# Attention on one core: in ten of sixteen turns VectorE takes four of the 66 exponential tiles by a polynomial, and their weighted sums move 26 tiles later

## The chip, the core and the metric

The kernel runs on one core of a Trainium2 chip. The metric is the device time of one execution in microseconds (us); lower is better. The engines named are TensorE (PE, with its weight loads as PEld), VectorE (DVE), ScalarE (ACT), GpSimd (POOL) and SyncE (SP, which only starts transfers here).

## What is computed

The reference runs two transformer layers over `x` of shape (2, 2048, 256). Layer 0 is linear attention with a gated feed-forward part and a feed-forward part rounded to FP4. Layer 1 is softmax attention with 16 heads of width 16 and then a routed feed-forward part, in which a descent over the scores picks 256 tokens of each sequence for the heavy branch. The change touches only the softmax attention of layer 1:

```python
B, N, C = x.shape          # 2, 2048, 256
H = 16
D = C // H                 # 16
...
scale = D ** (-0.5)
attn = jnp.einsum('bhqd,bhkd->bhqk', q, k) * scale
attn = jax.nn.softmax(attn, axis=-1)
out = jnp.einsum('bhqk,bhkd->bhqd', attn, v)
```

## The kernel before, around the change

`phase_attend` (from line 1408) takes the 2 x 16 heads in 16 **turns**, two heads (h = 0, 1) to a turn. A turn has 128 **units** `(h, kt, qc)`: the 128 keys of tile kt (16 of them) against 512 queries (4 groups qc). Units are put two by two into 66 **slots**, four of which hold one unit only (slots 8, 24, 41 and 57), so that 66 divides by the number of score banks (`BANKS_` = 3) and of exponential buffers (`HELD` = 6). Slots 0 to 32 belong to h = 0, slots 33 to 65 to h = 1.

- TensorE, `scores(i, s)`: up to two bf16 matmuls (line 1570) write slot s of turn i into the PSUM bank `s_sc`, number s % 3. It first waits until the slot three before has been read out of that bank.
- ScalarE, `turn(i)`: one exponential (line 1539) from the bank into the SBUF buffer `s_e`, number s % 6, slot after slot.
- TensorE, `weigh(i, g)`: for one (h, kt), four f32 matmuls (line 1582; the profile has two records for each, so a block of four is x8) add the values weighted by the exponentials into `s_ob`, one for each head of the pair. Each of the four uses 32 columns of the array.
- Per head, VectorE's `head(i, h)` copies the finished `s_ob` to `s_o` (line 1694), TensorE turns it back with four transposes (line 1589, `turn_out`), and VectorE divides by the sums (lines 1700 and 1704).

The order on TensorE is written out in `turn`: at step s it issues the scores of slot s + 3, then each `weigh` whose last unit lies in slot s. `turn_out(i - 1, 1)` comes at s = 3, behind that step's weigh, and `turn_out(i, 0)` at s = 35. Each engine runs its instructions in the order written, and waits on semaphores: `scores_ready`, `exp_done`, `weighed`, `o_copied`, `o_turned`, `o_kept`.

On VectorE a turn is `head(i, 0)`, then `head(i, 1)`; in turns 1 to 6 the routing's small operations stand between them, and `scale_rows` and `apply_factors` (lines 1865 to 1876) follow the second head of turns 8 and 9. `head(i, 1)` ends only after the transposes that TensorE issues at step 3 of the next turn. In turns 7 to 15, TensorE's and ScalarE's code of a turn holds nothing but attention.

Of the kernel before, what the change touches and what calls it, by code (L numbers as in the profile page):

```python
# [1405 lines left out]


def phase_attend(nc, T, S_, NT):
# [22 lines left out]
    ready_at = {g: max(place_of[h, kt, qc][0] for qc in range(QC)) for g, (h, kt) in enumerate(groups)}  # L1431
    last_group = [max(g for g, (h, kt) in enumerate(groups) if min(place_of[h, kt, qc][0] for qc in range(QC)) <= s) for s in range(n_slots)]
    last_slot = [ready_at[(h + 1) * KT - 1] for h in range(2)]
    TB = NT // 2
    N = TB * P
    log_k = math.log(FETCH)
    assert TB == 16
    with ExitStack() as c:
# [8 lines left out]
        names = dict(scores_ready=n_slots, exp_done=n_slots, weighed=len(groups), o_copied=2, o_turned=2, o_kept=2, v_ready=2)  # L1447
        S = {n: Uses(sem(n), k) for n, k in names.items()}
# [78 lines left out]
        @blk.scalar  # L1527
        def _(act):
            S["exp_done"].give(act)
            def turn(i):  # L1530
                for s, us in enumerate(slots):
                    n = 512 * len(us)
                    act.wait_ge(S["scores_ready"].sem, S["scores_ready"].now(i, s + 1))

# [20 lines left out]
            with act.Fori(KEY_TURN + 1, TURNS_) as i:  # L1555
                turn(i)

        @blk.tensor
        def _(pe):
            for n in ("scores_ready", "weighed", "o_turned"):  # L1560
                S[n].give(pe)
            pe.wait_ge(setup, NSET)

            def scores(i, s):

                pe.wait_ge(S["exp_done"].sem, S["exp_done"].now(i, s - BANKS_ + 1)) if s >= BANKS_ else pe.wait_ge(S["exp_done"].sem, S["exp_done"].before(i, n_slots + s - BANKS_ + 1))
# [6 lines left out]
            def weigh(i, g):
                h, kt = groups[g]
                pe.wait_ge(S["exp_done"].sem, S["exp_done"].now(i, ready_at[g] + 1))
                if kt == 0:
# [94 lines left out]
            with pe.Fori(SLOT_TURN + 1, TURNS_ - 1) as i:  # L1671
                turn(i)
            turn(TURNS_ - 1, more=False)
            turn_out(TURNS_ - 1, 1)

        @blk.vector
        def _(dve):
            for n in ("o_copied", "o_kept", "v_ready"):
                S[n].give(dve)
# [10 lines left out]
            def head(i, h):  # L1690
# [418 lines left out]
```

## Time and profile before

| | us |
|---|---|
| median of 3 runs | 2285.38 |
| lowest, highest | 2284.51, 2286.91 |
| the profiled execution: its own time | 2286.34 |
| its span in the trace | 2284.6 |

A core runs many stages; the attention of layer 1 lies between about 1176 and 2206 us from the span's start. A row of the timeline merges neighbouring instructions of one line; its second number reaches from the first start to the last end. In brackets stands the idle time before it and what ended it. Ends of matmuls are modelled, so the distance between two starts says more than a duration. A row of a stretch has its bounds and length, then the busy time of PE, PEld, DVE, ACT and POOL with the number of instructions, then the granted TensorE clock (1.00 is 2.4 GHz, 0.50 is 1.2 GHz), the share of the DMA engines and GB/s. A row of a group has its busy time, the mean ns of one, and behind the bar the engine's idle time before the group and what ended most of it.

### The profile page before, as it was taken

The page shows a single profiled execution, that of the slowest core. Times are in us where ns is not written, and L with a number is a line of the kernel's source. Part 1 is how long each engine was busy: PE and PEld are TensorE (multiplying, and loading weights), DVE is VectorE, ACT ScalarE, POOL GpSimd, SP SyncE. Part 2 cuts the span into 40 slices and gives each one's busy share as a digit, 9 for nine tenths or more (in the row PEclk, how much of TensorE's full clock was granted, in tenths as well). Part 3 has the DMA queues.
Part 4 walks back from the last instruction along what each step waited for, and adds up shares of the span by engine and source line. Part 5 has one row for each costly group of instructions (what it writes and reads, how often), then busy time and mean ns, then how long its engine had stood idle before and what let it go on. Part 6 is the DMA issues. An engine that isn't in the chain of part 4 may idle for free. (4 is left out here: it accounts for less than half of the span.)

```text
span 2284.6 us, 32023 instructions
## 1 busy us (share of the span) xinstructions
PE 2030.1 (89%) x10143; PEld 866.2 (38%) x10143; DVE 960.4 (42%) x2275; ACT 1399.7 (61%) x1965; POOL 320.2 (14%) x358
## 2 busy tenths in 40 slices
PE   2896998898898896767669999999999999999998
PEld 1454565565565563334322222222222222222237
DVE  8566686786776774766511333123000000000002
ACT  2332332332322321455559999999999999999972
POOL 5110131231231231333410000000100000000000
PEclk9897999999999998999869999999999999999999
DMA  6200000000000000022231100110111001110004
GB/s 191 65 0 1 1 0 0 0 0 0 0 0 0 0 0 7 28 91 86 93 102 29 29 19 25 29 29 20 43 29 28 28 14 28 28 28 23 19 1 157
DMA packets 59205, 72.50 MB, mean 32 GB/s; under 512 B 12814, under 2 KB 50616, under 8 KB 59128
## 3 DMA queue, kind: packets, MB, share of 16 engines
q1 hardware_dynamic: 52728, 67.55, 9.7%
q10 hardware_dynamic: 5824, 2.38, 0.4%
q0 software_dynamic: 576, 1.57, 0.2%
q8 instruction: 45, 0.74, 0.1%
q14 instruction: 32, 0.26, 0.0%
HBM read 45.38 MB, written 26.08 MB: 31 GB/s over the span
## 5 line engine op out<-in xcount | busy, mean ns | idle before, releaser
L1539 ACT ACTIVATE s_e<-s_sc 128x1024 f32<-128x1024 f32 (+1 forms) x1056 | 980.4, 1002 | 53.6 <-PE s_sc L1570 46.0
L1570 PE MATMUL s_sc<-s_q,s_k 99*128 99x512 bf16 x2048 | 536.7, 383 | 21.0 <-DMA s_q<-softmax_shift 19.1
L1582 PE MATMUL s_ob<-s_e,s_v 128*32 128x512 f32 x4096 | 547.2, 606 | 0.1
L1570 PEld LDWEIGHTS s_sc<-s_q,s_k 99*128 99x128 bf16 x2048 | 158.5, 98 | 529.8 <-ACT s_e L1539 392.6
L1694 DVE COPY s_o<-s_ob 128x512 f32<-128x512 f32 x32 | 22.1, 692 | 671.9 <-PE s_ob L1582 671.9
L1582 PEld LDWEIGHTS s_ob<-s_e,s_v 128*32 128x32 f32 x4096 | 80.6, 108 | 218.3 <-ACT s_e L1539 130.3
L730 ACT ACTIVATE m_th<-m_mm,t_bg 128x512 f32<-128x512 f32 (+1 forms) x48 | 33.0, 687 | 143.9 <-PE m_mm L654 143.9
L720 ACT ACTIVATE m_tf<-m_mm 128x352 f32<-128x352 f32 x64 | 29.7, 464 | 129.3 <-PE m_mm L621 129.2
L645 PE MATMUL m_out<-t_wdq,m_hqT 128*128 128x256 f32 (+1 forms) x384 | 97.2, 396 | 1.1 <-ACT m_hqT L677 1.1
L660 PE MATMUL m_out<-t_wd,m_hT 128*128 128x256 f32 (+1 forms) x384 | 94.5, 388 | 0.0
L621 PE MATMUL m_mm<-t_wgq,m_xqT 128*128 128x352 f32 x256 | 90.6, 477 | 3.9 <-DVEq L845 3.9
L1053 PE MATMUL p_qk<-t_wqkv,p_xT 128*128 128x512 f32 x128 | 73.5, 703 | 22.0 <-ACT p_xT L1097 22.0
L654 PE MATMUL m_mm<-m_x1T,t_wg 128*128 128x512 f32 (+1 forms) x192 | 91.3, 598 | 0.0
L654 PE MATMUL m_mm<-m_x1T,t_wu 128*128 128x512 f32 (+1 forms) x192 | 90.2, 592 | 0.0
L677 ACT COPY m_hqT<-m_tp 128x512 f32<-128x512 f32 x64 | 24.3, 434 | 103.2 <-PE m_tp L639 103.2
L621 PE MATMUL m_mm<-t_wuq,m_xqT 128*128 128x352 f32 x256 | 87.1, 463 | 0.0
L645 PEld LDWEIGHTS m_out<-t_wdq,m_hqT 128*128 128x128 f32 (+1 forms) x384 | 72.3, 197 | 24.5 <-issue 12.2
L660 PEld LDWEIGHTS m_out<-t_wd,m_hT 128*128 128x128 f32 (+1 forms) x384 | 69.3, 189 | 23.8 <-issue 15.3
L820 DVE TENSOR_TENSOR m_hf<-m_tf,m_uf 128x352 f32<-128x352 f32 x64 | 44.5, 704 | 68.6 <-ACT m_uf L721 65.5
L639 PE MATMUL m_tp<-t_ident,m_hq 128*128 128x128 f32 x192 | 31.8, 310 | 43.7 <-DVE m_hq L120 43.7
L1944 POOL DMA_INDIRECT x_rows<-o_routed,t_slot_row x4 | 4.1, 1019 | 470.7 <-DVE o_routed L2012 470.7
L475 PE MATMUL a_mm<-t_wqkv,a_xT 128*128 128x512 f32 x136 | 66.1, 609 | 0.0
(312 smaller groups left out, 2568.1 us busy)
## 6 DMA issues: line engine op xcount, KB each, us to landing
qk_parts<-p_partsT SPq DMA_DIRECT2D x48, 256.0 KB, 3.0
s_q<-qk_parts SPq DMA_DIRECT2D x192, 64.0 KB
s_k<-qk_parts SPq DMA_DIRECT2D x192, 64.0 KB
t_x<-in_L_attn_x SPq DMA_DIRECT2D x8, 512.0 KB, 3.8
xn_rows<-p_xn SPq DMA_DIRECT2D x8, 512.0 KB, 3.0
x_rows<-t_x SPq DMA_DIRECT2D x8, 512.0 KB, 4.3
t_v<-x_rows SPq DMA_DIRECT2D x8, 512.0 KB, 7.4
out<-t_v SPq DMA_DIRECT2D x16, 256.0 KB, 2.3
```

Of the source, the lines that this page charges most:

```text
L475: last = pe.matmul(mm[t % 2][:, :], xT[:, t, ch, :], T["wqkv"][:, ch, C:3 * C], start=ch == 0, stop=ch == CC - 1)
L621: last = pe.matmul(b[j][:, 0:HALF], xqT[:, t % 2, ch, :], wt[:, ch, half * HALF:(half + 1) * HALF], start=ch == 0, stop=ch == CC - 1)
L639: last = pe.transpose(b[0:rows, m % 4, :], hq[:, r0:r0 + rows], T["ident"][:, :])
L645: last = pe.matmul(b[:, 0:C], hqT[0:rows, m, :], T["wdq"][0:rows, m, :], start=m == 0, stop=m == len(FB) - 1)
L654: last = pe.matmul(b[j][0:rows, :], wt[:, ch, r0:r0 + rows], x1T[:, ch, :], start=ch == 0, stop=ch == CC - 1)
L660: last = pe.matmul(b[:, 0:C], hT[0:rows, m, n * P:(n + 1) * P], T["wd"][0:rows, m, :], start=m == 0, stop=m == len(GB) - 1)
L730: act.activation(th[0:rows, n % 2, :], pair[pk][0][0:rows, :], ACT.Silu, bias=T["bg"][0:rows, n:n + 1])
L820: dve.tensor_tensor(hf[:, half * HALF:(half + 1) * HALF], tf[:, half, :], uf[:, half, :], ALU.mult).then_inc(S["f_gated"].sem, 1)
L1053: last = pe.matmul(qkb[t % 2][:, :], xT[:, t % G, ch, :], T["wqkv1"][:, ch, 0:2 * C], start=ch == 0, stop=ch == CC - 1)
L1539: act.activation(ex_of(s)[:, 0:n], sc[s % BANKS_][:, 0:n], ACT.Exp, scale=D ** -0.5).then_inc(S["exp_done"].sem, 1)
L1570: last = pe.matmul(sc[s % BANKS_][:, j * 512:(j + 1) * 512], ks[h][:, kt * P:(kt + 1) * P], qs[h][:, qc * 512:(qc + 1) * 512], start=True, ...
L1582: last = pe.matmul(ob[h][32 * qc:32 * qc + 32, :], vh[h][:, kt, :], ex_of(s)[:, j * 512:(j + 1) * 512], start=kt == 0, stop=kt == KT - 1)
```

## The change

In turns 0 and 7 to 15, slots 4 and 7 (units kt 2, qc 0 and 1, and kt 3, qc 2 and 3, of h = 0) and slots 37 and 40 (the same of h = 1) are skipped by ScalarE. VectorE's new `exponentials(i, h)` reads the two slots of a head out of the bank (both lie in bank 1) and computes the exponentials in nine further operations over 2048 columns. It is called before `head(i, h)`. The other four units of kt 2 and 3 (slots 5 and 6) form one weigh at step 5 (38 for h = 1); the four from VectorE form one that comes behind the weigh of step 30 (63). TensorE waits for VectorE's read (`scores_taken`) where the slot before in the same bank is one of the skipped, and for `vector_exp` ahead of the moved weigh. `passed_over` lets ScalarE's semaphore count the skipped slots.

```diff
+    plain = [([(h, kt, qc) for qc in range(QC)], ready_at[g], False) for g, (h, kt) in enumerate(groups)]
+    shared, taken_slots = [], []
+    for h in range(2):
+        mine = plain[h * KT:(h + 1) * KT]
+        here = [([(h, 3, 0), (h, 3, 1), (h, 2, 2), (h, 2, 3)], ready_at[h * KT + 2], False)]
+        later = [([(h, 2, 0), (h, 2, 1), (h, 3, 2), (h, 3, 3)], last_slot[h] - 2, True)]
+        rest = mine[0:2] + here + mine[4:]
+        where = max(k for k, (_, when, _) in enumerate(rest) if when <= later[0][1]) + 1
+        shared += rest[:where] + later + rest[where:]
+        taken_slots.append((place_of[h, 2, 0][0], place_of[h, 3, 2][0]))
...
+        vy, vt, vf = (sb(n, [P, 2 * PER_SLOT * 512]) for n in ("vy", "vt", "vf"))
...
-            def turn(i):
+            def turn(i, bundles=plain, skipped=()):
+                passed_over = 0
                 for s, us in enumerate(slots):
+                    if s in skipped:
+                        passed_over += 1
+                        continue
...
-            def scores(i, s):
+            def scores(i, s, skipped=()):
 
-                pe.wait_ge(S["exp_done"].sem, S["exp_done"].now(i, s - BANKS_ + 1)) if s >= BANKS_ else pe.wait_ge(S["exp_done"].sem, S["exp_done"].before(i, n_slots + s - BANKS_ + 1))
+                if s - BANKS_ in skipped:
+                    pe.wait_ge(S["scores_taken"].sem, S["scores_taken"].now(shared_turn(i), skipped.index(s - BANKS_) + 1))
...
+                if from_vector:
+                    pe.wait_ge(S["vector_exp"].sem, S["vector_exp"].now(shared_turn(i), h + 1))
+                else:
+                    pe.wait_ge(S["exp_done"].sem, S["exp_done"].now(i, max(place_of[u][0] for u in us) + 1))
...
+            def exponentials(i, h):
+                earlier = [k for k, (_, _, from_vector) in enumerate(shared) if from_vector][h - 1]
+                for j, s in enumerate(taken_slots[h]):
+                    dve.wait_ge(S["scores_ready"].sem, S["scores_ready"].now(i, s + 1))
...
+                    dve.tensor_scalar(vy[:, j * 1024:(j + 1) * 1024], sc[s % BANKS_][:, :], LOG2E * D ** -0.5, -126.0, ALU.mult, ALU.max).then_inc(S["scores_taken"].sem, 1)
+                dve.wait_ge(S["scores_taken"].sem, S["scores_taken"].now(max(0, i - SLOT_TURN), 2 * h + 2))
+                dve.tensor_scalar(vt[:, :], vy[:, :], ROUND, None, ALU.add).then_inc(o.sem, o.one())
+                dve.wait_ge(o.sem, o.n)
+                dve.scalar_tensor_tensor(vf[:, :], vt[:, :], ROUND, vy[:, :], ALU.subtract, ALU.subtract).then_inc(o.sem, o.one())
+                dve.wait_ge(o.sem, o.n)
+                dve.tensor_scalar(vt[:, :].bitcast(U32), vt[:, :].bitcast(U32), 23, None, ALU.logical_shift_left).then_inc(o.sem, o.one())
+                dve.tensor_scalar(vy[:, :], vf[:, :], EXP_POLY[5], EXP_POLY[4], ALU.mult, ALU.add).then_inc(o.sem, o.one())
+                dve.wait_ge(o.sem, o.n)
+                dve.tensor_tensor(vy[:, :], vy[:, :], vf[:, :], ALU.mult).then_inc(o.sem, o.one())
+                for k in (3, 2, 1):
+                    dve.wait_ge(o.sem, o.n)
+                    dve.scalar_tensor_tensor(vy[:, :], vy[:, :], EXP_POLY[k], vf[:, :], ALU.add, ALU.mult).then_inc(o.sem, o.one())
+                dve.wait_ge(o.sem, o.n)
+                dve.scalar_tensor_tensor(vy[:, :], vy[:, :], EXP_POLY[0], vt[:, :], ALU.add, ALU.mult).then_inc(S["vector_exp"].sem, 1)
...
+                if i == 0 or i > SLOT_TURN:
+                    exponentials(i, 0)
                 head(i, 0)
...
+                if i == 0 or i > SLOT_TURN:
+                    exponentials(i, 1)
                 head(i, 1)
```

What stands on TensorE in a turn of the loop from step 3 to step 10, before (the slot's bank is the number behind `s_sc`, its buffer that behind `s_e`; the first row is the end of step 3, the next two are the scores of slots 7 and 8):

```order
L1589 MATMUL s_ob1<-t_ident,s_o1 128x128 x4
L1570 MATMUL s_sc1<-s_q0,s_k0 128x512 x2
L1570 MATMUL s_sc2<-s_q0,s_k0 128x512
L1582 MATMUL s_ob0<-s_e4,s_v0 32x512 x2
L1582 MATMUL s_ob0<-s_e5,s_v0 32x512 x2
L1570 MATMUL s_sc0<-s_q0,s_k0 128x512 x2
L1570 MATMUL s_sc1<-s_q0,s_k0 128x512 x2
L1582 MATMUL s_ob0<-s_e0,s_v0 32x512 x2
L1582 MATMUL s_ob0<-s_e1,s_v0 32x512 x2
L1570 MATMUL s_sc2<-s_q0,s_k0 128x512 x2
L1570 MATMUL s_sc0<-s_q0,s_k0 128x512 x2
L1570 MATMUL s_sc1<-s_q0,s_k0 128x512 x2
```

The same place on TensorE after the change:

```order
L1634 MATMUL s_ob1<-t_ident,s_o1 128x128 x4
L1610 MATMUL s_sc1<-s_q0,s_k0 128x512 x2
L1610 MATMUL s_sc2<-s_q0,s_k0 128x512
L1627 MATMUL s_ob0<-s_e0,s_v0 32x512 x2
L1627 MATMUL s_ob0<-s_e5,s_v0 32x512 x2
L1610 MATMUL s_sc0<-s_q0,s_k0 128x512 x2
L1610 MATMUL s_sc1<-s_q0,s_k0 128x512 x2
L1610 MATMUL s_sc2<-s_q0,s_k0 128x512 x2
L1610 MATMUL s_sc0<-s_q0,s_k0 128x512 x2
L1610 MATMUL s_sc1<-s_q0,s_k0 128x512 x2
```

The weigh between the scores of slots 10 and 11 has gone, so that the scores of slots 9 to 13 follow each other. It stands at step 30, behind that step's own weigh, where there was one block and now are two:

```order
L1610 MATMUL s_sc0<-s_q1,s_k1 128x512 x2
L1627 MATMUL s_ob0<-s_e5,s_v0 32x512 x2
L1627 MATMUL s_ob0<-s_e0,s_v0 32x512 x2
L1627 MATMUL s_ob0<-s_vy,s_v0 32x512 x4
L1610 MATMUL s_sc1<-s_q1,s_k1 128x512 x2
```

On VectorE, from the second head of one turn to the first of the next, the rows before are these four operations and again these four with number 0:

```order
L1694 COPY s_o1<-s_ob1 128x512
L1688 COPY s_v1<-t_v 128x16x16
L1700 RECIPROCAL s_rden<-s_ob1 128x16
L1704 TENSOR_TENSOR t_x<-s_ob1,s_rden 128x4x4x16
L1694 COPY s_o0<-s_ob0 128x512
```

After the change, at the same place:

```order
L1739 COPY s_o1<-s_ob1 128x512
L1733 COPY s_v1<-t_v 128x16x16
L1745 RECIPROCAL s_rden<-s_ob1 128x16
L1749 TENSOR_TENSOR t_x<-s_ob1,s_rden 128x4x4x16
L1759 TENSOR_SCALAR s_vy<-s_sc1 128x1024 x2
L1761 TENSOR_SCALAR s_vt<-s_vy 128x2048
L1763 SCALAR_TENSOR_TENSOR s_vf<-s_vt,s_vy 128x2048
L1765 TENSOR_SCALAR s_vt<-s_vt 128x2048
L1766 TENSOR_SCALAR s_vy<-s_vf 128x2048
L1768 TENSOR_TENSOR s_vy<-s_vy,s_vf 128x2048
L1771 SCALAR_TENSOR_TENSOR s_vy<-s_vy,s_vf 128x2048 x3
L1773 SCALAR_TENSOR_TENSOR s_vy<-s_vy,s_vt 128x2048
```

The two reads of the bank stand behind the division of the head before, and ahead of the next head's copy.

## Rows read from the trace of the kernel before

**Rows 1.** Stretch of one turn: busy time by engine and granted clock.

```profile
1856.24:1920.06 63.82, 63.82 (x393) 15.87 (x392) 3.15 (x8) 61.25 (x67) 0.00 (x0) 1.00 0.09 25
```

**Rows 2.** Costliest groups on the page: ScalarE's exponentials (busy, mean | idle, releaser).

```profile
L1539 ACT ACTIVATE s_e<-s_sc 128x1024 f32<-128x1024 f32 (+1 forms) x1056 | 980.4, 1002 | 53.6 <-PE s_sc L1570 46.0
```

**Rows 3.** Timeline of TensorE, first half of turn 11: start, length, line.

```profile
1890.93 1.06 PE L1582 MATMUL s_ob<-s_e,s_v 128*32 128x512 f32 x8
1891.93 0.66 PE L1589 MATMUL s_ob<-t_ident,s_o 128*128 128x128 f32 x4
1892.42 0.81 PE L1570 MATMUL s_sc<-s_q,s_k 99*128 99x512 bf16 x3
1893.16 1.06 PE L1582 MATMUL s_ob<-s_e,s_v 128*32 128x512 f32 x8
1894.16 1.04 PE L1570 MATMUL s_sc<-s_q,s_k 99*128 99x512 bf16 x4
...
1896.13 1.47 PE L1570 MATMUL s_sc<-s_q,s_k 99*128 99x512 bf16 x6
1897.53 1.06 PE L1582 MATMUL s_ob<-s_e,s_v 128*32 128x512 f32 x8
...
1916.96 1.06 PE L1582 MATMUL s_ob<-s_e,s_v 128*32 128x512 f32 x8
```

**Rows 4.** Timeline of TensorE, second half of the same turn.

```profile
1922.78 0.60 PE L1570 MATMUL s_sc<-s_q,s_k 99*128 99x512 bf16 x2
1923.30 1.07 PE L1582 MATMUL s_ob<-s_e,s_v 128*32 128x512 f32 x8
1924.30 0.82 PE L1570 MATMUL s_sc<-s_q,s_k 99*128 99x512 bf16 x3
```

**Rows 5.** Timeline of ScalarE at the first place.

```profile
1893.06 1.51 ACT L1539 ACTIVATE s_e<-s_sc 128x1024 f32<-128x1024 f32 x2 [0.51 <-PE s_sc L1570]
1894.80 1.94 ACT L1539 ACTIVATE s_e<-s_sc 128x1024 f32<-128x1024 f32 x2 [0.24 <-PE s_sc L1570]
```

**Rows 6.** Timeline of VectorE at both places: the divisions of the two heads.

```profile
1892.91 0.42 DVE L1704 TENSOR_TENSOR t_x<-s_ob,s_rden 128x256 f32<-128x256 f32 x1
...
1923.27 0.42 DVE L1704 TENSOR_TENSOR t_x<-s_ob,s_rden 128x256 f32<-128x256 f32 x1
```

**Rows 7.** Groups of VectorE by form, other stages too.

```profile
L1694 DVE COPY s_o<-s_ob 128x512 f32<-128x512 f32 x32 | 22.1, 692 | 671.9 <-PE s_ob L1582 671.9
L112 DVE TENSOR_SCALAR m_qm<-m_qm 128x1024 f32<-128x1024 f32 x8 | 5.6, 694 | 0.3
L116 DVE TENSOR_TENSOR m_qy<-m_qy,m_qm 128x1024 f32<-128x1024 f32 x8 | 9.8, 1224 | 0.3
L813 DVE SCALAR_TENSOR_TENSOR m_qpT<-m_eq,m_rq 128x512 f32<-128x512 f32 x16 | 11.1, 692 | 38.7 <-ACT m_rq L713 38.7
L868 DVE TENSOR_TENSOR m_hT<-m_tu,m_th 128x512 f32<-128x512 f32 x40 | 38.1, 968 | 5.4 <-DVE m_mixed L874 3.5 <-ACT m_tu L732 1.3
```

**Rows 8.** Timeline of VectorE, after the second head of turns 8 and 9.

```profile
1765.28 0.42 DVE L1704 TENSOR_TENSOR t_x<-s_ob,s_rden 128x256 f32<-128x256 f32 x1
...
1767.47 0.17 DVE L1871 TENSOR_SCALAR r_row_squares<-r_row_squares 128x4 f32<-128x4 f32 x1
...
1829.43 1.13 DVE L1876 TENSOR_SCALAR t_gathered<-t_gathered,r_row_factor 128x256 f32<-128x256 f32 x4
```

**Rows 9.** Timeline of TensorE around two of its waits.

```profile
934.22 1.53 PE L1058 MATMUL p_vz<-t_wqkv,p_xT 128*128 128x384 f32 x4 [2.54 <-ACT t_v L1108]
...
1501.13 0.60 PE L1570 MATMUL s_sc<-s_q,s_k 99*128 99x512 bf16 x2 [1.57 <-ACT s_e L1539]
...
1502.83 1.93 PE L1582 MATMUL s_ob<-s_e,s_v 128*32 128x512 f32 x8
```

**Rows 10.** Stretches around those two waits, columns as in rows 1.

```profile
930.00:935.00 5.00, 2.46 (x7) 0.92 (x6) 3.54 (x8) 4.04 (x6) 1.00 (x2) 1.00 0.00 0
...
1502.00:1506.00 4.00, 3.95 (x14) 0.75 (x14) 0.00 (x0) 2.98 (x4) 0.00 (x0) 0.57 0.18 52
```

More of the change, by code:

```diff
@@ L1403 @@
 DESCENT_TURNS, LEVEL_TURN, KEY_TURN, SLOT_TURN = (1, 2, 3), 4, 5, 6
+LOG2E = 1.4426950408889634
+ROUND = 1.5 * 2.0 ** 23 + 127.0
+EXP_POLY = (1.0000000716539006, -0.6931469670377182, 0.24022119726231153, -0.055507133174920245, 0.009675541244333858, -0.0013276457825541423)
 STEPS_IN_HALF = 8
@@ L1431, in phase_attend, with weighed_by, used_last @@
     ready_at = {g: max(place_of[h, kt, qc][0] for qc in range(QC)) for g, (h, kt) in enumerate(groups)}
-    last_group = [max(g for g, (h, kt) in enumerate(groups) if min(place_of[h, kt, qc][0] for qc in range(QC)) <= s) for s in range(n_slots)]
     last_slot = [ready_at[(h + 1) * KT - 1] for h in range(2)]
+    plain = [([(h, kt, qc) for qc in range(QC)], ready_at[g], False) for g, (h, kt) in enumerate(groups)]
[8 more added lines that the diff above has]
+        taken_slots.append((place_of[h, 2, 0][0], place_of[h, 3, 2][0]))
+        assert [place_of[u] for u in later[0][0]] == [(s, j) for s in taken_slots[h] for j in range(2)] and taken_slots[h][1] == taken_slots[h][0] + 3
+    on_vector = [s for pair in taken_slots for s in pair]
+    def weighed_by(bundles, s):
+        return max(k for k, (us, _, _) in enumerate(bundles) if any(place_of[u][0] == s for u in us))
+    def used_last(s, skipped):
+        k = s - HELD
+        while k in skipped:
+            k -= HELD
+        return k
     TB = NT // 2
@@ L1446, in phase_attend @@
         ob = [c.enter_context(nc.psum_tensor(f"s_ob{k}", [P, 512], F32)) for k in range(2)]
[L1447 removed]
+        names = dict(scores_ready=n_slots, exp_done=n_slots, weighed=len(groups), o_copied=2, o_turned=2, o_kept=2, v_ready=2, scores_taken=4, vector_exp=2)
         S = {n: Uses(sem(n), k) for n, k in names.items()}
@@ L1554, in _ @@
             act.activation(e[:, :, :], key[:, :, :], ACT.Exp).then_inc(R["exp_key_ready"], 1)
-            with act.Fori(KEY_TURN + 1, TURNS_) as i:
+            with act.Fori(KEY_TURN + 1, SLOT_TURN + 1) as i:
                 turn(i)
+            with act.Fori(SLOT_TURN + 1, TURNS_) as i:
+                turn(i, shared, on_vector)
         @blk.tensor
@@ L1562, in _ @@
             pe.wait_ge(setup, NSET)
-            def scores(i, s):
-                pe.wait_ge(S["exp_done"].sem, S["exp_done"].now(i, s - BANKS_ + 1)) if s >= BANKS_ else pe.wait_ge(S["exp_done"].sem, S["exp_done"].before(i, n_slots + s - BANKS_ + 1))
+            shared_turn = lambda i: 0 if isinstance(i, int) and i == 0 else i - SLOT_TURN
+            def scores(i, s, skipped=()):
+                if s - BANKS_ in skipped:
+                    pe.wait_ge(S["scores_taken"].sem, S["scores_taken"].now(shared_turn(i), skipped.index(s - BANKS_) + 1))
+                else:
+                    pe.wait_ge(S["exp_done"].sem, S["exp_done"].now(i, s - BANKS_ + 1)) if s >= BANKS_ else pe.wait_ge(S["exp_done"].sem, S["exp_done"].before(i, n_slots + s - BANKS_ + 1))
                 for j, (h, kt, qc) in enumerate(slots[s]):
@@ L1571, in scores, with weigh @@
                 last.then_inc(S["scores_ready"].sem, 1)
[L1573 to L1576, printed above, removed]
+            def weigh(i, k, bundles, skipped):
+                us, _, from_vector = bundles[k]
+                h = us[0][0]
+                if from_vector:
+                    pe.wait_ge(S["vector_exp"].sem, S["vector_exp"].now(shared_turn(i), h + 1))
+                else:
+                    pe.wait_ge(S["exp_done"].sem, S["exp_done"].now(i, max(place_of[u][0] for u in us) + 1))
+                if k % KT == 0:
                     pe.wait_ge(S["v_ready"].sem, S["v_ready"].now(i, h + 1))
                     pe.wait_ge(S["o_kept"].sem, S["o_kept"].before(i, h + 1))
-                for qc in range(QC):
+                for _, kt, qc in us:
                     s, j = place_of[h, kt, qc]
-                    last = pe.matmul(ob[h][32 * qc:32 * qc + 32, :], vh[h][:, kt, :], ex_of(s)[:, j * 512:(j + 1) * 512], start=kt == 0, stop=kt == KT - 1)
+                    src = vy[:, skipped.index(s) % 2 * 1024 + j * 512:skipped.index(s) % 2 * 1024 + (j + 1) * 512] if from_vector else ex_of(s)[:, j * 512:(j + 1) * 512]
+                    last = pe.matmul(ob[h][32 * qc:32 * qc + 32, :], vh[h][:, kt, :], src, start=k % KT == 0, stop=k % KT == KT - 1)
                 last.then_inc(S["weighed"].sem, 1)
@@ L1590, in turn_out, with turn @@
                 last.then_inc(S["o_turned"].sem, 1)
-            def turn(i, first=False, more=True, routing=None):
+            def turn(i, first=False, more=True, routing=None, bundles=plain, skipped=()):
                 for s in range(n_slots):
                     if s + BANKS_ < n_slots:
-                        scores(i, s + BANKS_)
+                        scores(i, s + BANKS_, skipped)
                     elif more:
@@ L1601, in turn @@
                         pe.wait_ge(R["vector_step"], steps_read[0])
-                    for g in range(len(groups)):
-                        if ready_at[g] == s:
-                            weigh(i, g)
+                    for k, (_, when, _) in enumerate(bundles):
+                        if when == s:
+                            weigh(i, k, bundles, skipped)
                     if s == 3 and not first:
@@ L1664, in _ @@
             pe.wait_ge(R["constants"], 1)
-            turn(0, first=True)
+            turn(0, first=True, bundles=shared, skipped=on_vector)
             for i in DESCENT_TURNS:
@@ L1671, in _ @@
             with pe.Fori(SLOT_TURN + 1, TURNS_ - 1) as i:
-                turn(i)
-            turn(TURNS_ - 1, more=False)
+                turn(i, bundles=shared, skipped=on_vector)
+            turn(TURNS_ - 1, more=False, bundles=shared, skipped=on_vector)
             turn_out(TURNS_ - 1, 1)
@@ L1677, in _ @@
         def _(dve):
-            for n in ("o_copied", "o_kept", "v_ready"):
+            for n in ("o_copied", "o_kept", "v_ready", "scores_taken", "vector_exp"):
                 S[n].give(dve)
```

16 lines of the change are left out of this document (11 added, 5 removed).

## The prediction, as it was made before the changed kernel ran

> **What bounds the kernel now.** The page's shares are no help here: in one turn of the attention TensorE is busy for all of 63.82 us and ScalarE for 61.25 us [rows 1], and each looks like the bound. Two further views separate them.
>
> The first is the distance between TensorE's starts. The first half of a turn has, after the transposes, a score block of three matmuls that lasts from 1892.42 to 1893.16 and one of six from 1896.13 to 1897.53: 0.74 and 1.40 us, so 0.22 us a matmul and about 0.1 us for each change from score to weigh. A weigh block takes 1.00 us (1890.93 to 1891.93, 1893.16 to 1894.16) [rows 3]. The second half has the same: two matmuls in 0.52 us, a weigh in 1.00 us [rows 4]. The reader is to see that nothing in these distances gives way. Had TensorE waited for ScalarE, its blocks would be stretched where ScalarE is behind and close up where ScalarE is idle. At 1893.06 and 1894.80 ScalarE had just been idle for 0.51 and 0.24 us, so that every exponential TensorE could need was finished, and the blocks beside those times are as long as everywhere else.
>
> The second is ScalarE's own pace. From 1894.80 two full tiles run back to back in 1.94 us; less the 1.02 us of the second (the first's end is the second's start, less some overlap), one starts 0.92 us after the other. A full tile followed by a short one gives the same: 1.51 - 0.59 = 0.92 [rows 5]. A turn has 62 full and 4 short tiles: 62 x 0.92 + 4 x 0.59 is at most 59.4 us, against 63.8. So ScalarE has over 4 us to spare in each turn. Most of it hides in gaps too short for the trace to show between records that overlap; what it does show ends on TensorE's scores in 46.0 of 53.6 us [rows 2]. TensorE sets the time, and ScalarE follows. Taking tiles from ScalarE buys nothing by itself; what TensorE must now wait for is the whole question.
>
> **The change, part by part.**
>
> *ScalarE's four tiles* (3.7 us a turn, 37 us in ten turns) come off an engine that waits. Gain: nothing.
>
> *TensorE's order.* The matmuls are the same ones. One weigh in each half moves from step 7 to step 30, where it joins another, so one change in each direction goes. The fixed part of a change was 0.1 us; I take 0.2 us for the pair, 20 times: a gain of 4 us.
>
> *VectorE's read of the bank* is an operation that the trace doesn't have: f32, one source in PSUM, 1024 columns. A copy of 512 columns out of PSUM takes 692 ns. From SBUF, a tensor-scalar operation does 1024 columns in 694 ns and a two-source one in 1224 ns [rows 7]. The bounds are thus 0.69 us (as from SBUF) and 1.38 us (twice the copy). I take 1.23 us: 692 ns for 512 columns is the pace of the slow form (L813 has it too), and 512 more columns cost that form some 0.53 us. The Trainium skill, "VectorE: DVE Perf Modes", "Why PSUM operands drop a tier", says that an f32 operand in PSUM runs at one element a cycle, since PSUM has a single read port there. By it the read is the slow form; without it, at 0.69 us, the sum below would be 10 us lower.
>
> *The wait for that read, first half.* TensorE's scores of slot 7 need bank 1, in which slot 4 lies. Before, they start at 1892.42, right behind the transposes [rows 3]. VectorE can't read slot 4 sooner than the division of the head before, which needs these same transposes, and ends at 1892.91 + 0.42 = 1893.33 [rows 6]. The read ends at 1893.3 + 1.23, and slot 7 starts at 1894.55 in place of 1892.42: 2.1 us in which TensorE stands still, with everything else of the turn queued behind. Scores of slot 4 had been ready for microseconds; it is VectorE's place in its own order that is late.
>
> *The same, second half.* Slot 40 needs slot 37. The transposes stand at step 35, and two score matmuls and a weigh come between them and slot 40, which starts at 1924.30 [rows 4]. The division ends at 1923.69 [rows 6], the read at 1924.9: a wait of 0.6 us.
>
> The second read of each half (slot 7, slot 40) ends about 1.9 us after its scores began, while TensorE is in the weigh of step 5 or 38 and the two matmuls of slot 9: no wait.
>
> *The gap where the weigh was.* The scores of slots 9 to 13 now stand in a row. Count from the start of the weigh at step 5: slot 9's first matmul starts at 1.0, its second 0.22 later, and ends 0.38 after that; ScalarE takes slot 9 from 1.63 to 2.65. Slot 12, in the same bank, would start at 1.0 + 6 x 0.22 = 2.3 and waits until 2.7: 0.4 us. Slot 13 needs slot 10, which ScalarE ends 0.92 later, at 3.6, while TensorE would be there at 3.1: 0.5 us. Together 0.9 us in each half, 20 times: here for once ScalarE is the slower, since the weigh that gave it time has gone. Behind step 10 TensorE's pace rules again.
>
> *The polynomial.* In nine operations of 2048 columns three are tensor-scalar from SBUF (0.694 + 0.53 = 1.23 us each) and six have two sources (1.224 + 1.07 = 2.29 us each) [rows 7]: 17.4 us, 17.7 with gaps. The second read ends near 1896.4, so the result is there at 1914.1. The moved weigh follows that of step 30, which starts at 1916.96 before [rows 3], and at about 1918.9 after the waits; the moved one begins at 1919.8. That leaves 5.7 us to spare, and some 5 us in the second half. It is hidden, and so is the head's copy behind it.
>
> *Routing.* In turn 9 the row sums stand between the division and the read: they end at 1767.64, the division at 1765.70 [rows 8], so 1.9 us more. In turn 10 the four scalings end at 1830.56, against about 1829.5 for the division before them: 1.05 us more. Together 3 us. In turn 0 no transposes precede slot 4, so the 2.1 us are not there.
>
> *The clock.* A wait of 1.57 us at 1501.13 (and a short one behind it) was followed by a fall: 0.57 of full speed in the 4 us from 1502, that is mostly 1.2 GHz, and the next weigh takes 1.93 us as shown for 1.06. A wait of 2.54 us at 934.22 left the clock at 1.00 [rows 9, 10]. The new wait of 2.1 us (3 to 4 us in turns 9 and 10) lies between. At 0.57 of 4 us, 1.7 us of full-speed work are lost in one fall; a part of it lies under the 0.9 us in which ScalarE is the slower, so I take 1.3 us, and a fall in five of the nine turns: 6.5 us, with bounds of nothing and 9 x 1.7 = 15 us.
>
> **Sum.** A late turn: 2.1 + 0.9 - 0.2 + 0.6 + 0.9 - 0.2 = 4.1 us; nine of them 36.9. Turn 0: 4.1 - 2.1 = 2.0. Routing 3.0. Clock 6.5. In all +48.4 us. The profiled execution took 2286.3 us in all, so 2334.7; it lies 1 us above the median of 2285.38, and on that scale the forecast is **2334 us**.
>
> **Rivals.**
> - *ScalarE is the bound after all.* For it speaks that most of TensorE's weight loads are put down to waits for `s_e`. Against it stand the equal distances. 40 tiles x 0.92 = 36.8 us less: 2249 us. It decides if TensorE's blocks shorten wherever ScalarE is ahead. [...] Chance 0.04.
> - *The wait for VectorE's read is hidden* (the read is short, or TensorE has other slack): what remains is 0.9 us in 20 halves less 4 us: +14, 2300 us. It needs VectorE to have read slot 4 some 2 us sooner than its order allows. Chance 0.06. That nothing at all changes, with ScalarE never in the way either, I give 0.03 (-4 us, 2281).
> - *The polynomial comes too late.* A two-source operation of 512 columns took 968 ns in another stage, 1.4 times the 692 [rows 7]; with 1.4 on all nine the chain is 24.4 us and 1 us late in both halves: +20 us, 2355. From 5.7 us more on, each further us costs 20. Chance 0.08.
> - *The clock falls in every late turn:* +9 us, 2343; inside the forecast.
>
> **How the numbers follow.** The forecast has 0.79 of the chance. Its own bounds: 10 us less with the short read, 6.5 less without falls, 9 more with falls in every turn, 3 more with the long read: 2317 to 2346. The rivals reach further on both sides; with the hidden wait partly in and the late polynomial in, 2305 to 2355 leaves out under 2 in 10. A difference of 0.2% (4.6 us) is about what a measurement of this kernel tells from none. Faster 0.05, within 0.2% 0.03, slower 0.92.
>
> **What would show it.** In the changed profile: a wait of TensorE of about 2.1 us on VectorE's read ahead of slot 7's scores, and of 0.6 us ahead of slot 40's; two short ones on ScalarE ahead of slots 12 and 13; reads of 1.23 us; no wait ahead of the moved weigh, and its block of x16 in about 1.9 us; late turns of some 68 us; falls of the clock behind some of the long waits. The prediction is wrong if slot 7 starts right behind the transposes, if the distances between TensorE's blocks shrink with ScalarE's lighter load, or if the moved weigh waits.

## Result and the profile after

| | before | after |
|---|---|---|
| median | 2285.73 | 2331.1 |
| lowest, highest (4 runs each) | 2284.51, 2286.91 | 2328.37, 2331.56 |
| the profiled execution's own time | 2286.34 | 2331.51 |
| its span | 2284.6 | 2329.8 |

After by before is 1.0196, 95% interval 1.0178 to 1.0214: slower by 2.0%. Forecast were 2334 us, 2305 to 2355. The kernel before, run again beside each of the experiments below, took about 2278 us in some executions and about 2286 us in others, on one and the same chip too, and its median there is the one or the other.

First the page. The groups of scores and of exponentials read (busy, mean | idle before, releaser):

```profile
L1572 ACT ACTIVATE s_e<-s_sc 128x1024 f32<-128x1024 f32 (+1 forms) x1016 | 941.3, 1007 | 138.0 <-PE s_sc L1610 126.5
L1610 PE MATMUL s_sc<-s_q,s_k 99*128 99x512 bf16 x2048 | 543.9, 385 | 56.8 <-DVE s_vy L1759 25.6
```

ScalarE has 40 exponentials fewer (1016, not 1056) and 39 us less to do, and its idle time on TensorE's scores grew from 46.0 [rows 2] to 126.5 us. It doesn't pull the end forward; it waits longer. The waits of TensorE in the attention (us in total, times, longest):

```profile
PE s_sc L1610 <- DVE s_vy L1759: 25.6, 19, 3.9
...
PE s_sc L1610 <- ACT s_e L1572: 12.1, 38, 1.6
```

Nineteen waits are on VectorE's read (ten turns, two halves, less turn 0's first). Of the 38 on ScalarE the longest, 1.57 us in turn 5, was there before; the others are short. A late turn that no fall of the clock touches, turn 13, answers to [rows 1]; its columns are those:

```profile
2050.53:2118.38 67.85, 64.27 (x393) 15.86 (x392) 42.55 (x31) 57.37 (x63) 0.00 (x0) 1.00 0.08 24
```

67.85 us in place of 63.82, that is 4.03 more; the matmuls are as many (393), so it is 4 us of standing still. TensorE's timeline of this turn answers to [rows 3, 4]; two places of turns 5 and 9 come first, by their time:

```profile
1503.63 0.60 PE L1610 MATMUL s_sc<-s_q,s_k 99*128 99x512 bf16 x2 [1.57 <-ACT s_e L1572]
...
1777.79 1.46 PE L1610 MATMUL s_sc<-s_q,s_k 99*128 99x512 bf16 x3 [3.90 <-DVE s_vy L1759]
1779.18 1.94 PE L1627 MATMUL s_ob<-s_e,s_v 128*32 128x512 f32 x8
...
2054.33 0.66 PE L1634 MATMUL s_ob<-t_ident,s_o 128*128 128x128 f32 x4
2056.93 0.82 PE L1610 MATMUL s_sc<-s_q,s_k 99*128 99x512 bf16 x3 [1.94 <-DVE s_vy L1759]
2057.68 1.06 PE L1627 MATMUL s_ob<-s_e,s_v 128*32 128x512 f32 x8
2058.68 1.47 PE L1610 MATMUL s_sc<-s_q,s_k 99*128 99x512 bf16 x6
2060.40 0.60 PE L1610 MATMUL s_sc<-s_q,s_k 99*128 99x512 bf16 x2 [0.26 <-ACT s_e L1572]
2061.31 0.61 PE L1610 MATMUL s_sc<-s_q,s_k 99*128 99x512 bf16 x2 [0.31 <-ACT s_e L1572]
2061.85 1.06 PE L1627 MATMUL s_ob<-s_e,s_v 128*32 128x512 f32 x8
...
2081.29 1.07 PE L1627 MATMUL s_ob<-s_e,s_v 128*32 128x512 f32 x8
2082.17 1.04 PE L1627 MATMUL s_ob<-s_vy,s_v 128*32 128x512 f32 x8
2083.14 1.04 PE L1610 MATMUL s_sc<-s_q,s_k 99*128 99x512 bf16 x4
...
2087.08 0.60 PE L1610 MATMUL s_sc<-s_q,s_k 99*128 99x512 bf16 x2
2087.52 0.60 PE L1634 MATMUL s_ob<-t_ident,s_o 128*128 128x128 f32 x4
...
2088.48 1.07 PE L1627 MATMUL s_ob<-s_e,s_v 128*32 128x512 f32 x8
2090.06 0.82 PE L1610 MATMUL s_sc<-s_q,s_k 99*128 99x512 bf16 x3 [0.51 <-DVE s_vy L1759]
```

Read it by starts. From the transposes to slot 7 it is 2.60 us (2054.33 to 2056.93) where it was 0.49: **2.10 us**. From the weigh to slot 40 it is 1.58 (2088.48 to 2090.06) where it was 1.00: **0.58**. The ten scores take from 2058.68 to 2061.85, 3.17 us. A run of four took 0.97 us before and one of six 1.40 [rows 3], so one score takes 0.215 us and what is left over, 0.11 us, is the change to the weigh; ten scores and a change are then 2.26 us: **0.91** is lost to banks that ScalarE still reads. The joined weigh takes from 2081.29 to 2083.14, 1.85 in place of 2 x 1.00, and with it one change less before it: **0.25** gained. The moved weigh starts 0.88 us behind its neighbour, with no wait.

VectorE's timeline of the same turn, and of turn 9 ahead of it, answers to [rows 6, 8]:

```profile
1774.23 0.42 DVE L1749 TENSOR_TENSOR t_x<-s_ob,s_rden 128x256 f32<-128x256 f32 x1
...
1776.43 0.17 DVE L1940 TENSOR_SCALAR r_row_squares<-r_row_squares 128x4 f32<-128x4 f32 x1
1776.51 1.23 DVE L1759 TENSOR_SCALAR s_vy<-s_sc 128x1024 f32<-128x1024 f32 x1
...
2055.32 0.42 DVE L1749 TENSOR_TENSOR t_x<-s_ob,s_rden 128x256 f32<-128x256 f32 x1
2055.66 1.21 DVE L1759 TENSOR_SCALAR s_vy<-s_sc 128x1024 f32<-128x1024 f32 x1
2057.57 1.22 DVE L1759 TENSOR_SCALAR s_vy<-s_sc 128x1024 f32<-128x1024 f32 x1 [0.70 <-PE s_sc L1610]
...
2074.12 2.29 DVE L1773 SCALAR_TENSOR_TENSOR s_vy<-s_vy,s_vt 128x2048 f32<-128x2048 f32 x1
...
2085.24 0.69 DVE L1739 COPY s_o<-s_ob 128x512 f32<-128x512 f32 x1 [8.83 <-PE s_ob L1627]
```

The first read ends at 2055.66 + 1.21 = 2056.87, and slot 7 starts at 2056.93. The polynomial begins at 2058.83 and ends at 2076.41, 5.8 us ahead of the weigh that needs it, and VectorE then waits 8.83 us for the head. VectorE's groups (mean ns of one behind the comma) answer to [rows 7]:

```profile
L1759 DVE TENSOR_SCALAR s_vy<-s_sc 128x1024 f32<-128x1024 f32 x40 | 48.8, 1220 | 21.7 <-PE s_sc L1610 21.7
...
L1763 DVE SCALAR_TENSOR_TENSOR s_vf<-s_vt,s_vy 128x2048 f32<-128x2048 f32 x20 | 45.8, 2292 | 0.7
```

The clock, in stretches of 10 us behind the waits of turns 9 to 12, and of turn 5 (answers to [rows 10]):

```profile
1775.00:1785.00 10.00, 6.90 (x25) 1.56 (x29) 8.64 (x13) 3.48 (x5) 1.06 (x1) 0.66 0.00 0
1847.00:1857.00 10.00, 8.38 (x32) 1.99 (x33) 8.73 (x9) 4.64 (x6) 0.00 (x0) 0.66 0.00 1
1919.00:1929.00 10.00, 9.69 (x52) 2.17 (x50) 9.78 (x7) 7.55 (x9) 0.00 (x0) 0.83 0.00 0
1987.00:1997.00 10.00, 8.94 (x42) 1.89 (x43) 8.74 (x7) 6.12 (x8) 0.00 (x0) 0.83 0.00 0
...
1502.00:1506.00 4.00, 2.12 (x16) 0.38 (x12) 0.89 (x2) 3.99 (x5) 0.00 (x0) 1.00 0.43 124
```

0.66 over 10 us is 6.8 us at 1.2 GHz, 0.83 is 3.4 us. The weigh at 1779.18 lasts 1.94 us for it.

**Where the 45.2 us are.** I set each half turn, from one `s_o` copy on VectorE to the next, against the same half before. The numbers are after less before:

| part | us |
|---|---|
| ahead of the attention | +0.6 |
| turn 0 (0.65 and 1.24) | +1.9 |
| turns 1 to 6: all the same, but turn 5 | -1.6 |
| turns 7 to 15, first halves 2.78, second 1.24, the last of all 0.91 | +35.9 |
| routing: turn 9 1.95, turn 10 1.05 | +3.0 |
| four falls of the clock: 1.94, 1.94, 1.25, 1.58 | +6.7 |
| behind the attention | -1.3 |

That is 45.2. Turn 5 has nothing of the change. Both kernels wait there 1.57 us for ScalarE's exponentials; before, the clock fell behind it [rows 9, 10], after, it did not.

### The profile page after: what moved, and what is told of

Its sections match the earlier page's. It is cut to its first block and busy times, and to the rows that moved or that the text cites. A ratio compares the mean times of both kernels' runs of the same rounds, so it can differ in the third digit from the quotient of the medians.

```text
span 2329.8 us, 32156 instructions
## 1 busy us (share of the span) xinstructions
PE 2040.0 (88%) x10143; PEld 867.1 (37%) x10143; DVE 1354.7 (58%) x2495; ACT 1360.7 (58%) x1925; POOL 320.5 (14%) x358
## 3 DMA queue, kind: packets, MB, share of 16 engines
q0 software_dynamic: 576, 1.57, 0.2%
## 5 line engine op out<-in xcount | busy, mean ns | idle before, releaser
L1572 ACT ACTIVATE s_e<-s_sc 128x1024 f32<-128x1024 f32 (+1 forms) x1016 | 941.3, 1007 | 138.0 <-PE s_sc L1610 126.5
L1610 PE MATMUL s_sc<-s_q,s_k 99*128 99x512 bf16 x2048 | 543.9, 385 | 56.8 <-DVE s_vy L1759 25.6
L1627 PE MATMUL s_ob<-s_e,s_v 128*32 128x512 f32 x3936 | 528.4, 609 | 0.0
L1771 DVE SCALAR_TENSOR_TENSOR s_vy<-s_vy,s_vf 128x2048 f32<-128x2048 f32 x60 | 137.5, 2292 | 2.0
```

The lines of the kernel that those rows point to most:

```text
L1771: dve.scalar_tensor_tensor(vy[:, :], vy[:, :], EXP_POLY[k], vf[:, :], ALU.add, ALU.mult).then_inc(o.sem, o.one())
```

## The experiments

The theory is the prediction's: TensorE waits for VectorE's reads and, where ten scores stand in a row, for ScalarE; neither ScalarE's load nor the polynomial counts. The rivals are that ScalarE is the bound, that the polynomial's work costs time, and that the new order of the weighs costs it and VectorE's read does not.

Ratios are to the kernel before, run beside the experiment on the same chip. Beside the ratio I read by how much each half turn of the profiled execution is longer or shorter than the same half before.

**1. ScalarE with half of the work.** The kernel before, each exponential on half its columns.

```diff
-act.activation(ex_of(s)[:, 0:n], sc[s % BANKS_][:, 0:n], ACT.Exp, ...)
+act.activation(ex_of(s)[:, 0:n // 2], sc[s % BANKS_][:, 0:n // 2], ACT.Exp, ...)
...
+for k in range(HELD):
+    dve.memset(ex[k][:, :], 1.0).then_inc(setup, 1)
```

> The kernel before, with each exponential on ScalarE over half of its columns only (the other halves of the buffers hold ones, so the output is not the reference's). Theory, TensorE sets the time: ScalarE's load of about 59 us a turn falls to about 37 us, and TensorE's blocks keep their lengths (0.97 and 1.00 us); time 2284 to 2287 us. Rival, ScalarE sets the time: sixteen turns lose a good part of 22 us each, down to TensorE's sum; the time falls by 36 us or more.

Measured: 2282.1 against 2278.68 us, ratio 1.0007 [0.9996, 1.0018]. In microseconds that is below the 2284 to 2287 expected, which were counted from 2285.7. The group of the exponentials on its page:

```profile
L1540 ACT ACTIVATE s_e<-s_sc 128x512 f32<-128x512 f32 (+1 forms) x1056 | 566.7, 583 | 455.4 <-PE s_sc L1571 455.1
```

414 us of ScalarE's work are gone (980.4 before, [rows 2]), and each of the half turns lasts as long as before to 0.02 us, but two. The last half is 0.3 shorter. In the first half of turn 5 ScalarE loads two tables of 1.28 us each between its exponentials, and TensorE waits; that half is 2.9 shorter, of which 1.6 is a fall of the clock that this execution didn't have and 1.3 a shorter wait. Against these stands the edit's own cost: VectorE fills the six buffers with ones first, and TensorE is idle for 22.63 us before its first scores, where it was 19.14. Outside these two places ScalarE is not the bound.

**2. The change without the polynomial.** The nine operations are left out, the two reads stay.

```diff
-dve.tensor_scalar(vt[:, :], vy[:, :], ROUND, None, ALU.add)...
...
-dve.scalar_tensor_tensor(vy[:, :], vy[:, :], EXP_POLY[0], vt[:, :], ALU.add, ALU.mult)...
+dve.sem_inc(S["vector_exp"].sem, 1)
```

> The changed kernel without the nine operations behind the two reads of each half; the weighed sums of the four units use the scaled scores themselves, so the output is not the reference's. Theory, the polynomial is hidden behind 26 steps: no change, 2329 to 2333 us. Rival, it is late or in TensorE's way: some 10 us or more less.

Measured: 2328.15 us, ratio 1.0219 [1.0192, 1.0245], which is no less than the 1.0196 of the changed kernel. Its undisturbed half turns are again 2.78 and 1.24 longer than before. Its falls of the clock lie in turns 7, 9 and 13, and not in 9 to 12. The 17.6 us on VectorE are hidden.

**3. The first read ahead of the division.** In `head`, slot 4 (37) is read between the copy and the wait for the transposes.

```diff
             def head(i, h):
+                head_copy(i, h)
...
+                if j < TURNS_ and (j == 0 or j > SLOT_TURN):
+                    read_scores(j, 1 - h, 0)
                 dve.wait_ge(S["o_turned"].sem, S["o_turned"].now(i, h + 1))
```

> The changed kernel with the first read of each half moved on VectorE to between the copy and the division of the head before. Theory, the place of the read is what TensorE waits for: the waits of 2.1 us (nine) and 0.6 us (ten) go, with the 3 us of the routing turns and the 6.7 us of the slower clock; 2331.1 - 19.0 - 5.8 - 3.0 - 6.7 = 2296.6, so 2295 to 2299 us. What remains over the kernel before is 20 times 0.66 us: the waits for banks of 0.9 us less 0.25 us for the change of tile shape saved. Rival, the read is slow wherever it stands (contention for the bank): 2315 us or more.

Measured: 2295.6 against 2278.68 us, ratio 1.0067 [1.0045, 1.0089]. VectorE, at the end of turn 12:

```profile
2025.80 1.23 DVE L1764 TENSOR_SCALAR s_vy<-s_sc 128x1024 f32<-128x1024 f32 x1
2029.35 0.26 DVE L1750 RECIPROCAL s_rden<-s_ob 128x16 f32<-128x16 f32 x1 [2.32 <-PE s_ob L1634]
```

The read is over at 2027.0, 1.6 us before the transposes even start, and TensorE doesn't wait for it. Each half of the ten turns is now 0.66 longer than before, but for the first halves of turns 9 and 10 and the last half of all (0.34): 2.1 and 0.6 us were the place of one instruction in VectorE's order. What remains is 0.91 - 0.25. Turn 9 keeps 3.3 and turn 10 keeps 1.2, since the second read still stands behind the routing's operations; that these 3.1 us would go too was expected wrongly. The time lies in the expected range partly by luck: the range was counted from 2285.7 us, and the kernel before took 7 us less here.

**4. The order alone.** The changed order on TensorE, but ScalarE takes all 66 tiles (the four into `vy`).

```diff
+if s in skipped:
...
+    act.activation(vy[:, at:at + n], sc[s % BANKS_][:, 0:n], ACT.Exp, ...)
...
-    exponentials(i, 0)
...
-    exponentials(i, 1)
```

> The changed kernel's order on TensorE with all 66 tiles on ScalarE, which writes the four taken tiles to the buffer of their own; nothing of them on VectorE. Theory, ScalarE's relief is worth nothing and the missing weigh costs 0.66 us net in each half: the same as the run with the read first, 2295 to 2300 us. Rival, VectorE's share is worth something where ScalarE sets the pace: this one is slower than the run with the read first by several us, up to 37.

Measured: 2291.94 against 2278.68 us, ratio 1.0053 [1.0037, 1.0069]. Each half of the ten turns is 0.66 us longer than before (the last 0.33), as in experiment 3, and turns 9 and 10 are no exception here, as no read stands behind the routing: that is 3.1 of the 3.7 us between the two. With four tiles more on ScalarE and none on VectorE, the half turns are the same: what ScalarE was relieved of was worth nothing. The 2295 to 2300 us expected were counted from 2285.7.

**5. The order alone, with quick exponentials at the gap.** Experiment 4 with the exponentials of slots 9, 10, 42 and 43 on half their columns.

```diff
+if skipped and s in (9, 10, 42, 43):
+    n //= 2
...
+for k in range(HELD):
+    dve.memset(ex[k][:, :], 1.0).then_inc(setup, 1)
```

> The run with the order alone, and in its ten turns the exponentials of slots 9, 10, 42 and 43 over half of their columns (ones or earlier values stand in the rest, so the output is not the reference's). Theory: the run of ten score matmuls waits for two full tiles of ScalarE through three banks; with 0.59 us in place of 1.02 both waits go and the saved change of tile shape is left, -0.25 us in each of 20 halves: 5 us below the kernel before, ratio 0.998. Rival: the ten take 3.2 us for a reason of TensorE's own; then the ratio stays at about 1.005, 12 us above.

Measured: 2284.79 against 2285.97 us, ratio 1.0001 [0.9989, 1.0012]. TensorE's first scores of the attention and its ten scores in turn 13, and below them the first scores in the kernel before:

```profile
1174.42 4.45 PE L1613 MATMUL s_sc<-s_q,s_k 99*128 99x512 bf16 x10 [22.83 <-DVE s_e L1732]
...
2049.19 2.39 PE L1613 MATMUL s_sc<-s_q,s_k 99*128 99x512 bf16 x10
2051.51 1.06 PE L1628 MATMUL s_ob<-s_e,s_v 128*32 128x512 f32 x8
```

```profile
1175.36 4.43 PE L1570 MATMUL s_sc<-s_q,s_k 99*128 99x512 bf16 x10 [19.14 <-DMA s_q<-softmax_shift]
```

The ten scores take 2.32 us in place of 3.17, and no wait stands in brackets. Each half of the ten turns is 0.19 shorter than before (the last of all 0.52). So 0.85 of the 0.91 us was ScalarE at slots 9 and 10, and without it the new order would be a small gain. The ratio doesn't show this gain of some 4 us (I had expected 0.998), since the edit has a cost of its own: VectorE fills six buffers with ones first, and TensorE is idle for 22.83 us before its first scores, not 19.14. The 3.7 us more there and the 4 us less in the half turns cancel.

**6. Experiment 3 with the remaining weigh one step later** (6 and 39), so that two runs of five and eight scores take the place of the ten.

```diff
-... ready_at[h * KT + 2], False)]
+... ready_at[h * KT + 2] + 1, False)]
```

> The run with the read first, and the weigh of the four units that stay with ScalarE at step 6 (39) instead of 5 (38), so that the scores stand 5 and 8 in a row. Theory: one wait for a bank of 0.4 us is left of two with 0.9 us; less the 0.25 us, +0.15 us in each of 20 halves: 3 us above the kernel before, 8 to 10 us below the run with the read first. Rival: the second read of VectorE, now wanted sooner, takes the place of the waits: no better than that run.

Measured: 2290.76 against 2286.07 us, ratio 1.0021 [1.0012, 1.0030]. TensorE, first half of a late turn:

```profile
1994.08 1.25 PE L1610 MATMUL s_sc<-s_q,s_k 99*128 99x512 bf16 x5
1995.26 1.07 PE L1627 MATMUL s_ob<-s_e,s_v 128*32 128x512 f32 x8
1996.26 1.47 PE L1610 MATMUL s_sc<-s_q,s_k 99*128 99x512 bf16 x6
1997.98 0.60 PE L1610 MATMUL s_sc<-s_q,s_k 99*128 99x512 bf16 x2 [0.25 <-ACT s_e L1572]
```

One short wait instead of two; a half turn costs 0.18 (1.24 or 2.78 in the change itself). Nine tenths of the slow-down are mended (0.21% is left of 1.96%). The medians are 4.7 us apart; the trace's attention is 7.4 us longer than before, and 3.7 of that lie in the first half of turn 9 and 1.2 in that of turn 10, since the second read still stands behind the routing's operations.

**7. The first read done twice.**

```diff
+if j == 0:
+    dve.tensor_scalar(vt[:, 0:1024], sc[s % BANKS_][:, :], LOG2E * D ** -0.5, -126.0, ALU.mult, ALU.max)...
...
```

> The changed kernel with the first read of each half done twice. Theory: each of the 19 waits grows by the 1.25 us of one more read, +24 us; with waits of 3.3 us the clock falls in nearly all of the nine late turns at 1.9 us each in place of 6.7 us in all, +11 us: 35 us above the changed kernel, ratio to the kernel before 1.035. If the clock does not follow the length of the wait, +24 us: 1.030. Rival, the waits are not for the read: no change, 1.020.

Measured: 2369.55 against 2286.07 us, ratio 1.0371 [1.0355, 1.0386], a little over the 1.035 expected. TensorE in turn 13:

```profile
2079.82 1.40 PE L1610 MATMUL s_sc<-s_q,s_k 99*128 99x512 bf16 x3 [3.20 <-DVE s_vy L1762]
...
2115.80 0.82 PE L1610 MATMUL s_sc<-s_q,s_k 99*128 99x512 bf16 x3 [1.77 <-DVE s_vy L1762]
```

The waits grow from 1.94 to 3.20 and from 0.51 to 1.77, each by 1.26 us: one read of 1.22 us and its distance. So whatever the read takes longer is on the path in full, in both halves. Beside that every late turn now has a fall of the clock, in one half or both: 17 us in all, where the changed kernel had 6.7.

**8. All weighs two by two** in the kernel before, which keeps every exponential longer and so has 11 buffers.

```diff
-PER_SLOT, BANKS_, HELD = 2, 3, 6
+PER_SLOT, BANKS_, HELD = 2, 3, 11
-                        if ready_at[g] == s:
+                        if ready_at[g | 1] == s:
```

> The kernel before with weighs two by two in all 16 turns (8 score matmuls, then 16 of the weigh) and 11 exponential buffers instead of 6. By a count of changes of tile shape alone: 16 x 0.25 us less in each turn, 64 us faster. By the banks: in steady state the last slot of a run of four needs the exponential of the first, so a period is 1.86 + 0.6 + 1.05 + 0.43 + 0.14 = 4.1 us against 3.93: some 2 us a turn more, 20 to 40 us slower. I expect the second.

Measured: 2336.95 against 2286.07 us, ratio 1.0223 [1.0207, 1.0239]: 51 us, more than the 20 to 40 I expected. TensorE:

```profile
1808.00 1.47 PE L1570 MATMUL s_sc<-s_q,s_k 99*128 99x512 bf16 x6
1809.72 0.60 PE L1570 MATMUL s_sc<-s_q,s_k 99*128 99x512 bf16 x2 [0.25 <-ACT s_e L1539]
1810.26 1.92 PE L1582 MATMUL s_ob<-s_e,s_v 128*32 128x512 f32 x16
1812.11 1.69 PE L1570 MATMUL s_sc<-s_q,s_k 99*128 99x512 bf16 x7
1813.73 1.92 PE L1582 MATMUL s_ob<-s_e,s_v 128*32 128x512 f32 x16
```

A pair (eight scores, two weighs) takes 4.11 us where two single ones of before take 3.93: the joined weigh saves 0.25, but eight scores in a row run into the three banks and lose 0.43. The run of seven, beside a slot of one unit, lasts 1.62 us and loses nothing. The rest comes from the pairs at the transposes, where a run of eight to ten stands (waits of 0.55, 0.33 and 0.31 us).

**9. Pairs only at the four slots of one unit** (8, 24, 41, 57), in the kernel before: the run of seven without the run of eight. To make these pairs, the weigh of slot 3 (36) goes one step later.

```diff
+    weigh_at = dict(ready_at)
+    for first in [s for s, z in enumerate(sizes) if z < PER_SLOT]:
+        weigh_at |= {g: first for g, s in ready_at.items() if first - 4 < s <= first}
+        weigh_at |= {g: first - 4 for g, s in ready_at.items() if s == first - 5}
-                        if ready_at[g] == s:
+                        if weigh_at[g] == s:
```

> The kernel before with two weighs joined only at the four slots of one unit (8, 24, 41, 57), so that each longer run of scores begins with a short tile, in all 16 turns; the weigh of step 3 at step 4 and of 36 at 37; 11 exponential buffers. By the rule found: a run that begins with a short tile (7 matmuls) has its fourth slot's bank free in time, since ScalarE ends the short tile 1.0 us after the run's start and the slot is wanted at 1.1; no waits, and 4 x 0.25 us less a turn: 16 us less, ratio 0.993. Rival: the waits for banks move behind the joined weighs and eat the gain: ratio 1.000 or more.

Measured: 2273.09 against 2279.02 us, ratio 0.9967 [0.9956, 0.9978]: **0.3% below the kernel before**, and each of its twelve runs (2275.34 us at most) below each of the 17 of that one (2277.01 at least). TensorE in turn 9, and one row of its weight loads:

```profile
1786.80 1.89 PE L1574 MATMUL s_sc<-s_q,s_k 99*128 99x512 bf16 x7
1787.59 0.11 PEld L1574 LDWEIGHTS s_sc<-s_q,s_k 99*128 99x128 bf16 x2 [0.46 <-ACT s_e L1543]
1788.62 1.92 PE L1586 MATMUL s_ob<-s_e,s_v 128*32 128x512 f32 x16
...
1802.27 1.76 PE L1574 MATMUL s_sc<-s_q,s_k 99*128 99x512 bf16 x7
1803.96 1.92 PE L1586 MATMUL s_ob<-s_e,s_v 128*32 128x512 f32 x16
```

The gain is half of what I expected, 0.24 and 0.20 us in the two halves of a late turn and not 0.50. The runs of seven last 1.82 us behind the transposes and 1.69 elsewhere, where 1.62 was the pace without a wait: 0.20 + 0.08 of two times 0.25 go again. The weight loads show where. Three scores from 1786.80 take until 1787.45 at 0.215 each, and the load for the next slot stands at 1787.59, 0.14 late; the last slot's stands at 1788.08, 0.06 more. Both rows name ScalarE, which empties the banks, as what ended the wait. So it is the banks again, with waits too short for the rows of the matmuls. No run has the eleven buffers alone, and the profiled execution began its attention 4.2 us earlier and took 2.9 us less behind it; I don't ascribe these two to the edit, whose part is the steps of the half turns.

## Why the prediction was right

- **What bounds.** TensorE, with ScalarE 4 us a turn behind it. Experiment 1 takes 414 us from ScalarE, and but for turn 5 and the last half no half turn changes; experiment 4 gives it the four tiles back for nothing.
- **The read.** Taken at 1.23 us between 0.69 and 1.38; measured 1220 ns. The Trainium skill, "VectorE: DVE Perf Modes", "Why PSUM operands drop a tier", caps an f32 operand in PSUM at the slowest mode, 1x. This trace agrees, with 1220 ns for 1024 f32 columns from PSUM against 694 from SBUF [rows 7]. In experiment 3, at another place, it takes 1.23 us too.
- **Its place.** 2.1 and 0.6 us forecast, 2.10 and 0.58 measured; experiment 3 takes both away by the order alone, experiment 7 adds one read to both.
- **The gap of the weigh.** 0.9 us forecast, 0.91 measured. For slots 12 and 13 it was 0.4 and 0.5; by the starts they are 0.43 late (2058.68 to 2060.40, less six scores) and 0.48 (2060.40 to 2061.31, less two), though the rows show only 0.26 and 0.31 as idle. Experiment 5 takes nearly all of it away.
- **The joined weigh.** 0.2 forecast, 0.25 measured: 0.11 for the change to the weigh, and 0.14 for the one back.
- **The polynomial.** 17.7 us with 5.7 to spare forecast (5 in the second half); 17.6 measured with 5.8 to spare, 5.8 in the second half too. It is hidden, by experiment 2.
- **Routing.** 1.9 and 1.05 forecast, 1.95 and 1.05 measured.
- **The clock.** The sum of 6.5 us was right (6.7), how it comes about was not. I had five falls of 1.3 us; there were four, two of them twice as long (6.8 us at 1.2 GHz, 1.94 us lost each) behind the longest waits of 3.90 and 2.99 us. That the sum fits is partly luck: experiment 2 has the same waits and three falls, of 5.0 us in all.

Against the sum of +48.4 the profiled execution has +45.2. The nine late turns gave 35.9 for 36.9, as the first halves come to 2.78 and the second to 1.24 for 2.8 and 1.3, and the last half of all to 0.91. The rest was no step of mine: the fall of turn 5 that didn't happen (1.6), and 0.7 outside the attention, where the first fall behind it lasted 3.4 us and not 6.8.

The rivals fell by the same runs. The hidden wait (+14 us, 2300) needed an earlier place in VectorE's order; experiment 3 is that kernel, and took 2295.6, which is 16.9 over the kernel before beside it.

## What to carry over

Before work is moved off an engine, halve that engine's work where it stands and see if anything moves: the busy times of 61.25 and 63.82 us looked alike, and taking work off the first was worth nothing. Where an engine works in fixed order and also empties a buffer that another waits for, ask what that step stands behind, and not only how long it takes: the read of 1.22 us cost 2.1 because it stood behind a division, which itself waited for TensorE. In this kernel, with three banks, a run of seven scores that holds a short slot lost 0 to 0.20 us, a run of eight 0.43 and one of ten 0.91. A joined weigh saves 0.25, so that joins paid only where a short slot keeps the run at seven. And when an experiment needs an edit beside the one it is about (here the buffers filled with ones), look for that edit's own cost before the ratio is read.

## What the runs showed of the hardware

- **Equal waits, unequal falls of the clock.** The changed kernel and experiment 2 have the same waits. Their 14 waits of 1.94 us were followed by four falls, in turns 11 and 12 of the one and 7 and 13 of the other. The wait of 2.99 us in turn 10 had a fall of 6.8 us in the one and none in the other; the wait of 1.57 us in turn 5 had one before, none after. With 3.20 us (experiment 7) six of seven fell. In the changed kernel a fall cost 1.25 to 1.94 us. One execution's falls are not another's; a ledger by half turns sets them apart from what an edit costs.
- **A change between score and weigh costs TensorE about 0.11 us one way and 0.14 the other.** The scores use the array as one piece of 128 columns, the weighs as pieces of 32. The number format changes as well, from bf16 to f32, but it is not what costs: in turn 13 two scores ahead of the transposes, which are f32 over 128 columns, take 0.44 us (2087.08 to 2087.52), hardly more than 2 x 0.215, and two scores ahead of a weigh take 0.52 [rows 4]. The Trainium skill, "TensorEngine Tiling (Array Packing)", "Key Properties", has a change of tiling mode drain the engine. The rows agree as far as they show it: a change in both directions costs 0.25 us (two weighs apart 2 x 1.00, joined 1.85, and one change to a weigh less).
